# Variance sums of a layer norm: squares added in pairs on VectorE, four TensorE sums a section in place of eight

**Profiler page.** The page is one execution under the profiler, slowest core; times in us unless marked ns, Lnnn a source line. Parts: engine busy times, 40 slices in busy tenths (PEclk is TensorE's granted clock), DMA queues, the critical chain, the costliest instruction groups (busy, mean ns, idle before and its releaser), DMA issues.

```text
span 1662.2 us, 29035 instructions; the slowest of 8 cores (1648.4 to 1662.2 us)
## 1 busy us (share of the span) xinstructions
PE 1574.0 (95%) x8816; PEld 764.5 (46%) x8816; DVE 1008.7 (61%) x1833; ACT 778.3 (47%) x1333; POOL 603.7 (36%) x692
## 2 busy tenths in 40 slices
PE   5999999999999999999978999999999999999997
PEld 2554455555554444444433444444444444444444
DVE  3775633546666757857765464853575643954658
ACT  4571404434442443434354454554554554554545
POOL 0000000004776877877514344053332353143440
PEclk9999999999999999999989999999999999999999
DMA  7693200215775785757465000500006000230004
GB/s 245 194 266 84 89 1 14 77 51 144 217 217 174 221 223 162 193 167 194 151 201 166 29 26 6 186 39 1 26 27 202 1 26 0 100 130 1 26 24 155
DMA packets 65477, 185.15 MB, mean 111 GB/s; under 512 B 14512, under 2 KB 14896, under 8 KB 65328
## 3 DMA queue, kind: packets, MB, share of 16 engines
q1 hardware_dynamic: 36144, 108.66, 20.3%
q0 software_dynamic: 24576, 57.87, 12.9%
q10 hardware_dynamic: 4608, 16.78, 3.2%
HBM read 136.17 MB, written 48.23 MB: 111 GB/s over the span
## 4 chain that ended last, share of the span: by engine, by line
PE 61%; DVE 14%; DMA 10%; issue 8%; POOL 4%; ACT 2%; DVEq 1%; SPq 0%; POOLq 0%; ACTq 0%
PE PQf L794 11%; DMA sct<-scT 7%; PE AV L712 6%; PE AV L640 6%; PE PQf L815 6%; PE AV L794 6%; PE PQf L675 4%; PE AV L675 4%; PE AV L815 3%; PE AV L770 2%; PE AV L665 2%; POOL tw L529 2%; DVE xr L1082 2%; PE PQf L665 2%; DVE bn L874 2%
## 5 line engine op out<-in xcount | busy, mean ns | idle before, releaser
L712 PE MATMUL AV<-RK,ptr 128*128 128x512 bf16 x1056 | 254.0, 382 | 1.4 <-ACT xr L1283 1.4
L554 POOL TENSOR_TENSOR gTA<-yA 128x512 bf16<-128x512 f32 x96 | 102.7, 1072 | 341.5 <-ACT yA L1241 341.5
L1275 ACT COPY ptr<-PT 128x512 bf16<-128x512 bf16 (+3 forms) x144 | 78.8, 547 | 269.9 <-PE PT L701 269.7
L483 POOL DMA_DIRECT2D qwt<-qwT x96 | 58.9, 613 | 391.0 <-PE AV L712 391.0
L554 POOL TENSOR_TENSOR gTB<-xr 128x512 bf16<-128x512 f32 x96 | 122.1, 1283 | 96.0 <-DVE xr L1073 91.1
L529 POOL TENSOR_TENSOR tw<-tw,sct 128x512 f32<-128x512 f32 x96 | 127.2, 1325 | 49.9 <-DMA sct<-scT 42.4
L712 PEld LDWEIGHTS AV<-RK,ptr 128*128 128x128 bf16 x1056 | 97.8, 98 | 95.0 <-issue 4.4
L1073 DVE TENSOR_SCALAR xr<-PQf,b1c 128x512 f32<-128x512 f32 x64 | 47.6, 743 | 132.8 <-PE PQf L794 132.8
L675 PE MATMUL PQf<-RK,qT 128*128 128x512 bf16 (+2 forms) x528 | 122.7, 375 | 0.9 <-DVE qT L970 0.9
L794 PE MATMUL PQf<-hTbA,RK 128*128 128x512 bf16 x512 | 121.5, 383 | 0.0
L794 PE MATMUL PQf<-hTbB,RK 128*128 128x512 bf16 x512 | 120.9, 379 | 0.0
(11 more groups left out here) (198 smaller groups left out, 2986.7 us busy)
## 6 DMA issues: line engine op xcount, KB each, us to landing
qwt<-qwT POOLq DMA_DIRECT2D x96, 256.0 KB, 4.7
sct<-scT POOLq DMA_DIRECT2D x96, 256.0 KB, 5.7
xr<-x ACTq DMA_DIRECT2D x32, 512.0 KB, 5.2
xr<-x SPq DMA_DIRECT2D x32, 512.0 KB, 5.6
x2s<-xr SPq DMA_DIRECT2D x32, 512.0 KB, 4.7
h0s<-x2nT SPq DMA_DIRECT2D x32, 256.0 KB, 5.5
xtD<-x2s SPq DMA_DIRECT2D x16, 512.0 KB, 5.4
out<-hTfA SPq DMA_DIRECT2D x16, 512.0 KB, 5.9
```

The lines of the kernel that those rows point to most:

```text
L554: g.tensor_tensor(out=sl(gT[e], m, 512), in0=ya, in1=ya, op=ALU.mult).then_inc(g_sq, 1)
L712: mm = t.matmul(AV1[:, h * 512:(h + 1) * 512], lhsT=ptr[:, (k % 2) * 512 + b * 128:(k % 2) * 512 + (b + 1) * 128], rhs=val(c, b, h), start ...
L1275: a.copy(out=ptr[:, (k % 2) * 512:(k % 2) * 512 + w * 128], in_=PT[y % 2][:, 0:w * 128]).then_inc(a_pt, 1)
```

**Starting point.**

| what | before |
| --- | --- |
| time, median of 3 runs | 1665.94 us (1662.69 to 1667.35) |
| the profiled execution: its time / its span | 1663.72 us / 1662.2 us |
| spans of the 8 cores | 1648.4 to 1662.2 us |
| TensorE (PE) busy | 1574.0 us, 95% |
| VectorE (DVE) busy | 1008.7 us, 61% |
| ScalarE (ACT) busy | 778.3 us, 47% |
| GpSimd (POOL) busy | 603.7 us, 36% |
| variance sums (L770): matmuls | 96 for A, 96 for B, median 379 ns each |
| idle of PE ahead of those for GpSimd's squares | A 11.1 us in 4 waits, B 5.0 us in 5 |
| squares on GpSimd (L554), from 1074 us on | A mean 1068 ns, B 1278 ns |
| A's scaled tiles on VectorE (L1082), from 1074 us on | mean 930 ns |

**Computes.**

```python
def _qlora_linear(x, q, scale, bias, la, lb):
    w = _dequant(q, scale)
    base = jnp.einsum('btd,od->bto', x, w) + bias
    lora = jnp.einsum('btr,or->bto', jnp.einsum('btd,rd->btr', x, la), lb)
    return base + lora
def _layernorm(x, g, b):
    mu = jnp.mean(x, axis=-1, keepdims=True)
    var = jnp.mean(jnp.square(x - mu), axis=-1, keepdims=True)
    return (x - mu) * jax.lax.rsqrt(var + EPS) * g + b
h = x
for blk in range(3):
    y = _qlora_linear(h, qweights[2 * blk], ...)
    y = _layernorm(y, ln_gamma[blk], ln_beta[blk])
    y = jax.nn.gelu(y, approximate=False)
    y = _qlora_linear(y, qweights[2 * blk + 1], ...)
    h = y + h
...
x = x + _layernorm(attention(_layernorm(x)))
x = x + _layernorm(ffn(_layernorm(x)))
```

**Patch.** VectorE gets a new operation, `paired`, which adds two neighbouring tiles of squares in bf16, in place; TensorE then sums four such tiles a set in place of eight. The sums of A stand after column products 3, 5 and 7 of A (blocks 1 and 2), and the fourth after B's second; in block 0 of a group after 4 and 6 of A (the very first group after 6 and 7), the others after B's first and second. Those of B stand after 4 and 6 of B and, as before, after the first two of the section behind. In VectorE's order `paired` of A stand ahead of B's first `take` (three) and after it (one); of B after B's `take` 2, 4 and 6, and the fourth after the first `update`, or in block 2 ahead of the first `row_stats`, that is behind the last `rest`.

```diff
-                def variance(g, b, e, m):
+                def variance(g, b, e, p):
                     k = c1(g, b, e)
-                    t.wait_ge(g_sq, k + m + 1)
-                    if m == 0 and k:
+                    t.wait_ge(v_sp, k // 2 + p + 1)
+                    if p == 0 and k:
                         t.wait_ge(a_ln, ln_before(g, b, e))
-                    mm = t.matmul(VAR, lhsT=onesm[:], rhs=sl(gT[e], m, 512), start=(m == 0), stop=(m == NJ - 1))
-                    if m == NJ - 1:
+                    mm = t.matmul(VAR, lhsT=onesm[:], rhs=sl(gT[e], 2 * p, 512), start=(p == 0), stop=(p == 3))
+                    if p == 3:
                         mm.then_inc(p_var, 1)
...
-                        if m < 2 and before is not None:
-                            variance(*before, 6 + m)
-                        if m >= 2:
-                            variance(g, b, e, m - 2)
+                        if m == 0 and before is not None and before[1] == 0:
+                            variance(*before, 2)
+                        if m == 1 and before is not None:
+                            variance(*before, 3)
+                        if (g, b, e) == (0, 0, 0):
+                            if m >= 6:
+                                variance(g, b, e, m - 6)
+                        elif e == 0 and b:
+                            if m in (3, 5, 7):
+                                variance(g, b, e, m // 2 - 1)
+                        elif m in (4, 6):
+                            variance(g, b, e, m // 2 - 2)
...
+                def paired(g, b, e, p):
+
+                    k = c1(g, b, e)
+                    v.wait_ge(g_sq, k + 2 * p + 2)
+                    v.tensor_tensor(out=sl(gT[e], 2 * p, 512), in0=sl(gT[e], 2 * p, 512),
+                                    in1=sl(gT[e], 2 * p + 1, 512), op=ALU.add).then_inc(v_sp, 1)
+
...
+                        for p in range(3):
+                            paired(g, b, 0, p)
                         for m in range(NJ):
                             take(g, b, m)
+                            if m == 0:
+                                paired(g, b, 0, 3)
+                            if m in (2, 4, 6):
+                                paired(g, b, 1, m // 2 - 1)
                             for j in SPREAD[m]:
                                 scaled(g, b, 0, j)
...
                         if b < 2:
                             for m in range(NJ):
                                 update(g, b, 0, m)
+                                if m == 0:
+                                    paired(g, b, 1, 3)
...
                         else:
+                            paired(g, b, 1, 3)
                             row_stats(g, 0, 0)
```

More of the change, by code:

```diff
@@ L219, in build @@
         v_wv, v_mw, v_cen, v_ws, v_om = (sem(n) for n in ("v_wv", "v_mw", "v_cen", "v_ws", "v_om"))
-        v_y, v_z, v_h, v_lo, v_mv, v_s3, v_o = (sem(n) for n in (
-            "v_y", "v_z", "v_h", "v_lo", "v_mv", "v_s3", "v_o"))
+        v_y, v_z, v_h, v_lo, v_mv, v_s3, v_o, v_sp = (sem(n) for n in (
+            "v_y", "v_z", "v_h", "v_lo", "v_mv", "v_s3", "v_o", "v_sp"))
         a_wc, a_ln, a_rs, a_pt, a_vp, a_exp = (sem(n) for n in ("a_wc", "a_ln", "a_rs", "a_pt", "a_vp", "a_exp"))
@@ L818, in lin2 @@
                         if m < 2 and before is not None:
-                            variance(*before, 6 + m)
+                            variance(*before, 2 + m)
                 def last(g, e, before):
@@ L842, in last @@
                             if ss == 0 and before is not None:
-                                variance(*before, 6 + h)
+                                variance(*before, 2 + h)
                             for o in range(4 * h, 4 * h + 4):
```

**Forecast.** The prediction took TensorE to bound the feed-forward part, with VectorE nearly as long in B's first layer and setting the time in block 2. Terms -8.6 + 6 + 7 - 3 = about +1 us gave 1667 us, range 1653 to 1680.

**Effect.** Run time went up by 0.61%.

The changed kernel takes 1676.14 us (median of 5 runs, 1670.94 to 1677.97) against 1665.94 us: ratio 1.0061, 95% interval 1.0038 to 1.0084. It is slower, by about 10 us. The time lies inside the predicted range, 9 us above the predicted 1667 us.

The account below looks back on a forecast made before the run.

Parts of the forecast that it names:

- That A's sums are gained: A's first layer, VectorE idle: the 40 sums that go there were counted as kept, 8.6 us.
- 3 us at group starts: Group starts: later sums take back some 3 us of the waits for A's squares.
- That the sums saved in B's section bring nothing: B's first layer: the 56 sums that go there, 12.1 us, counted as lost, VectorE's order being nearly as long.
- 0.45 us for an addition with its wait: VectorE: estimated cost of one bf16 addition with its wait for the square, 0.45 us; no row gave it.
- a slack of 0.6 us: Block 1: A's last gelu ends at 1167.28, TensorE needs it at 1167.91, a slack of 0.6 us.
- +6 us for blocks 0 and 1: Blocks 0 and 1: B section ends 3 x 0.45 - 0.6 = 0.7 us later, eight times: +6 us.
- Block 2: Block 2: VectorE already sets the time; four additions add 4 x 0.45 = 1.8 us, four times: +7 us.
- the strongest way to a slower kernel: VectorE: an addition costs 0.68 us like the fp32 multiply, giving 1676 us; slower by over 0.3% had chance 0.37.

**Why the prediction was right on the mechanism and low on its size.**

A and B are the two sets of 512 tokens (e = 0 and e = 1). A block runs TensorE through the first layer of A, the first of B, the second of A, the second of B. During B's first layer VectorE takes B's eight tiles out of PSUM (`take`), with A's eight scaled tiles (`scaled`) between them, ScalarE applies A's gelu behind each, and GpSimd squares what each take brings. A's second layer needs all eight gelus.

**The main cause.** The change makes the kernel 10 us slower (1676.1 against 1665.9 us, ratio 1.0061, 1.0038 to 1.0084) because set B's additions stand ahead of set A's last scaled tiles in VectorE's fixed order, and TensorE's next section begins by reading A's gelu. With only B's additions left out (its sums then cover half of the features), and TensorE's matmuls unchanged, the kernel takes 1646.4 us, 30 us less. With all additions kept, but B's first three moved behind B's last take and B's sums moved back with them, it takes 1657.8 us, so 18 of the 30 us go with the place. The traces put them into blocks 0 and 1: there B's additions cost 20.4 us, and the move gives back 15.8; in block 2 they cost 7.6 us and the move gives back 1.7, as VectorE's whole work sets the time there. With A alone in pairs the kernel takes 1648.5 us, with B alone in pairs 1690.0 us.

**That A's sums are gained: right, a little low.** The prediction counted 8.6 us in A's first layer, where VectorE idles, and 3 us at group starts, 11.6 in all. The traces show 14.4 us less in that section; 2.5 of them lie in the very first one, whose length differs from trace to trace, and the other eleven gave 11.9. A alone in pairs gains about 18 us (ratio 0.9887), as B's section then also loses a few of A's sums.

**That the sums saved in B's section bring nothing: right.** B's first layer became 13.4 us shorter over the run, and the sections behind it 36.5 us longer. Even without a single addition of B, its four sums less a section bring nothing that can be told from A alone in pairs (0.9881 and 0.9887): VectorE's chain of takes and scaled tiles already nearly filled the section, so TensorE came earlier to the same wait.

**The step that was mis-sized: 0.45 us for an addition with its wait.** The prediction let each of the three additions ahead of A's last scaled tile cost VectorE that much, with a slack of 0.6 us before TensorE waits for A's gelu, and so had +6 us for blocks 0 and 1. In block 1 the first addition is cheap, 0.33 us from start to start. But the second and third follow a take, so they wait for the square before and then meet the square that this take has just released on GpSimd. From a take to the next scaled tile it was 0.66 us and is now 2.17, 1.51 more each. Two things come back: two scaled tiles no longer meet that square (2.24 us before, 1.21 after) and the last one is 0.17 us shorter. So three additions cost (0.33 + 2 x 1.51 - 1.03 - 0.17) / 3 = 0.72 us each. Less the slack of 0.6 us that is about +1.5 us for each of the eight B sections of blocks 0 and 1, where the prediction had +0.7. (Two small terms nearly cancel: the chain of scaled tiles starts 0.22 us earlier after B's first matmul, and TensorE takes the gelu up 0.15 us after its end.) The traces give 23.75 us more in the second layer of A less 8.53 us saved in B's first, 15.2 / 8 = +1.9; without the 3.0 us of clock told below it is 12.2 / 8 = +1.5. The Trainium skill, page "SBUF — State Buffer", section "Who interferes with whom", says that a VectorE instruction with two inputs in SBUF contends with a GpSimd instruction that reads SBUF, that the shared ports are an exclusive lock, and that issue order decides who is blocked. The trace agrees for this addition: it started at 1161.13 us while a square ran until 1162.02, and ended at 1162.30, 1.17 us long in place of 0.41.

**Block 2: right, the size with some luck.** The prediction said that VectorE already set the time there, and added 1.8 us a block for four additions. Measured: B's first layer 4.8 us less, the rows of A and B 12.9 us more, (12.9 - 4.8) / 4 = 2.0 us a block. But the additions don't cost 0.45 us each: three took 0.41 us and one, that met a square, 1.18, and A's last multiply now met a square too, 1.52 us where it took 0.68, while the three rests behind it met less of one, 1.99 us from start to start where it was 2.78.

**The clock was not in the sum.** In the last group, after the wait of 2.40 us for A's gelu, eight matmuls took 3.34 us in place of 1.89, at a mean granted clock of 0.55 from 1559.5 to 1562.6 us, so mostly at 1.2 GHz; the section before had run at full clock, 2.4 GHz. The two second layers of A in that group (blocks 0 and 1) took 18.91 and 19.25 us where the other six took 17.6, together 3.0 us. Behind each of the four waits of 4.83 us in block 2 the granted clock was 0.50, for instance from 1232.2 to 1235.5 us; what that cost beside VectorE's own work there isn't separated. The clock is a smaller part of the loss, and follows from the waits.

**The sum.** -14.4 in A's first layer, +15.2 in blocks 0 and 1, +8.1 in block 2: +8.9 us in the feed-forward part of the profiled execution (its span is 7.2 us longer, as that part also begins 1.7 us earlier), and 10.2 between the medians. The prediction had -11.6, +6 and +7. Its sum of +1 us, with nearly even chances for faster and slower, did not say which way the kernel would move. It named 1676 us as the strongest way to a slower kernel, with 0.68 us for an addition, so +11 in blocks 0 and 1 and +11 in block 2. That this is the measured time is luck: the terms were +15.2 and +8.1, and the addition is not as slow as an fp32 multiply, it waits for GpSimd and is held by it.

**What to carry to other kernels.**

Work that is taken from a full engine and put on a half idle one is priced at the point of that engine's order where it is put: the same 96 additions cost 10 us in one place and, with B's sums moved back as well, left a gain of 8 in another, because in the first they stood ahead of tiles that the full engine needs next. Before a sum is moved, find the section in which the receiving engine has a chain nearly as long as the section (here 0.6 us of slack in 16) and keep everything that isn't needed soon behind that chain. When a consumer is moved, its producer must be done by then: waits that stand one behind the other can also cost clock.

**What the runs showed of the hardware that was not expected.**

- The bf16 addition of 128 x 512 takes 0.41 us alone, against 0.68 us for the fp32 multiply of the same shape: 1.7 times as fast by the records, 1.8 times from start to start (0.33 against 0.60 us). The Trainium skill, page "VectorE: DVE Perf Modes", section "Rules for kernel authors", gives 2x for a dense bf16 tensor_tensor from SBUF to SBUF; the trace shows somewhat less at 512 columns.
- Beside a square that GpSimd has begun, the same addition takes 1.17 us and GpSimd loses nothing (two squares in 2.35 us). Beside fp32 multiplies two squares took 2.80 us, and two multiplies 2.31 us where they take 1.28 alone, so there both sides lose.
- In the changed kernel six of TensorE's eight waits of 2.40 us left the granted clock at full speed; two were followed by a stretch at half clock, and so were all four waits of 4.83 us. With B's additions moved back, a wait of 1.07 us and one of 0.70 us close behind each other were followed by half clock in five of eight places; in one of them eight matmuls took 3.26 us in place of 1.89, at a mean granted clock of 0.56. With the second wait removed, all eight of these sections took 16.7 to 16.9 us, without such a stretch.
